# Three shared PSUM banks for builds and turns beside the attention; query and key weights multiplied once

**Profile.** The page is one execution under the profiler, slowest core; times in us unless marked ns, Lnnn a source line. Parts: engine busy times, 40 slices in busy tenths (PEclk is TensorE's granted clock), DMA queues, the critical chain, the costliest instruction groups (busy, mean ns, idle before and its releaser), DMA issues.

```text
span 6202.7 us, 111602 instructions
## 1 busy us (share of the span) xinstructions
PE 5145.4 (83%) x41944; PEld 3757.8 (61%) x41944; DVE 3786.7 (61%) x6063; ACT 2564.4 (41%) x4935; POOL 2334.7 (38%) x2152
## 2 busy tenths in 40 slices
PE   1199999758888888888888888875999999969997
PEld 0166666537777777777777777752555555536665
DVE  4688888566666666666666666645888888630001
ACT  0056666535555555555555555542222222100001
POOL 3212200037776776777777676630000000001110
PEclk6599999979999999999999999987999999869999
DMA  6246655346666666666666666662444444226664
GB/s 176 69 170 206 212 198 197 117 145 177 175 181 175 175 176 180 179 177 177 179 176 176 179 178 180 174 200 87 167 176 163 161 175 167 111 99 205 205 205 128
DMA packets 821660, 1047.25 MB, mean 169 GB/s; under 512 B 466783, under 2 KB 693588, under 8 KB 793796
## 3 DMA queue, kind: packets, MB, share of 16 engines
q1 hardware_dynamic: 730901, 887.57, 43.8%
q0 software_dynamic: 87488, 151.98, 11.5%
q10 hardware_dynamic: 2738, 0.54, 0.0%
HBM read 638.27 MB, written 414.22 MB: 170 GB/s over the span
## 4 chain that ended last, share of the span: by engine, by line
PE 74%; ACT 9%; DVE 8%; issue 4%; POOL 2%; DMA 2%; SPq 1%; DVEq 0%; POOLq 0%; ACTq 0%
PE psum L1387 58%; PE psum L1598 7%; PE psum L1641 3%; ACT R L1741 3%; PE psum L1619 3%; DVE R L865 3%; ACT H L1741 2%; PE psum L1674 2%; ACT HT L1741 1%; DVE H L865 1%; ACT X L1741 1%; POOL R L798 1%; ACT att L1741 1%; DVE lns L871 1%; POOL ACC L791 1%
## 5 line engine op out<-in xcount | busy, mean ns | idle before, releaser
L842 POOL DMA_INDIRECT G<-gather_table,cols_pc x908 | 999.7, 1101 | 557.4 <-issue 246.3
L1387 PE MATMUL psum<-R,HT 128*128 128x384 bf16 x6076 | 1085.2, 326 | 59.8 <-DVEq L1376 59.8
L842 POOL DMA_INDIRECT H<-gather_table,cols_pc x896 | 973.2, 1086 | 388.2 <-issue 246.7
L1387 PE MATMUL psum<-R 128*128 128x98 bf16 (+3 forms) x6858 | 991.2, 283 | 77.6 <-DVE R L865 56.5
L1741 ACT ACTIVATE H<-psum 128x512 f32<-128x512 f32 (+1 forms) x752 | 420.1, 559 | 1461.4 <-PE psum L1619 792.1
L1741 ACT ACTIVATE R<-psum 128x512 f32<-128x512 f32 (+3 forms) x1270 | 737.8, 582 | 608.3 <-PE psum L1641 302.0
L1310 DVE CUSTOM_DVE_ANT_0 R<-psum,R,att 128x512 f32<-128x512 f32 x451 | 338.6, 751 | 1030.0 <-PE psum L1387 1022.7
L1741 ACT ACTIVATE HT<-psum 128x784 bf16<-128x784 f32 (+2 forms) x1079 | 711.4, 678 | 388.8 <-PE psum L1387 336.8
L865 DVE TENSOR_TENSOR ACC<-ACC 128x1568 bf16<-128x1568 bf16 x896 | 830.2, 968 | 0.0
L1387 PEld LDWEIGHTS psum<-R,HT 128*128 128x128 bf16 x6076 | 567.0, 97 | 383.9 <-DVEq L1376 60.1
L1387 PE MATMUL psum<-R,l 128*128 128x512 f32 (+1 forms) x1647 | 729.9, 525 | 8.3 <-DMA R<-attr_parts 5.5
(11 more groups left out here) (235 smaller groups left out, 6918.5 us busy)
## 6 DMA issues: line engine op xcount, KB each, us to landing
weighted_blocks<-R SPq DMA_DIRECT2D x252, 512.0 KB
adjacency_blocks<-HT SPq DMA_DIRECT2D x74, 1568.0 KB, 5.9
ACC<-weighted_blocks SPq DMA_DIRECT2D x28, 3136.0 KB, 10.5
R<-weighted_blocks SPq DMA_DIRECT2D x28, 3136.0 KB, 10.4
HT<-adjacency_blocks SPq DMA_DIRECT2D x50, 1568.0 KB, 6.5
H<-local_dst_pairs SPq DMA_DIRECT2D x113, 512.0 KB
R<-attr_parts SPq DMA_DIRECT2D x451, 99.0 KB
weighted_blocks<-ACC SPq DMA_DIRECT2D x84, 512.0 KB
```

What stands on the lines that cost most here:

```text
L842: pool.indirect_dma_start(out=slot(p)[:, 0:F], out_offset=None, in_=table, in_offset=edge).then_inc(s_g[p // GR % 8], 16)
L1387: return nc.tensor.matmul(o, lhs_t, rhs, start=start, stop=stop)
```

**Old kernel.**

- median of the runs: 6202.88 us
- the profiled execution, its own time: 6204.46 us
- its span in the profile: 6202.7 us
- TensorE (PE) busy: 5145.4 us, 83%
- VectorE (DVE) busy: 3786.7 us, 61%
- ScalarE (ACT) busy: 2564.4 us, 41%
- GpSimd (POOL) busy: 2334.7 us, 38%
- attention groups (row L1310 of the page): 451

**Task.**

```python
q_all = x @ Wq.T + bq
k_all = x @ Wk.T + bk
v_all = x @ Wv.T + bv
e = edge_attr @ We.T
q = q_all[dst]
k = k_all[src] + e
v = v_all[src] + e
alpha = (q * k).sum(-1) * scale
amax = jax.ops.segment_max(alpha, dst, num_segments=N)
ex = jnp.exp(alpha - amax[dst])
denom = jax.ops.segment_sum(ex, dst, num_segments=N)
w = ex / denom[dst]
agg = jax.ops.segment_sum(v * w[:, None], dst, num_segments=N)
out = agg + x @ Wskip.T + bskip
...
# third layer: messages weighted by a number of each edge, summed by node, then a product
msgs = edge_values[:, None] * X[src]
AX = jax.ops.segment_sum(msgs, dst, num_segments=X.shape[0])
return jnp.einsum('nd,od->no', AX, W) + b
```

**Change tried.** Builds and turns of the loop no longer have banks of their own kind. A list `made` is laid out, in the order in which they are issued, and the c-th item uses bank 1, 2 or 7 by `c % 3`, and waits for the copy of item c - 3. The first turn of a pass stands, on TensorE, behind the queries' product and the turning of the gathered rows, and on ScalarE its copy stands behind the copy of the turned rows. Before the loop, the query weights are multiplied once with `C`, the scale is put on this product, and the biases become columns `cols[:, 7:8]` and `xbias`; `h`, turned, is then multiplied with the result, and the stage of products that made the queries is gone.

```diff
@@ -159,10 +159,11 @@
         cols = sb("cols", [P, 8])
         b2row = sb("b2row", [1, F])
         Wm = sb("Wm", [P, 7, P])
-        WT = sb("WT", [P, 4, P])
+        WT = sb("WT", [P, 3, P])
         C = sb("C", [P, FX])
         VX = sb("VX", [P, X1])
         VXT = sb("VXT", [X1, P])
+        xbias = sb("xbias", [X1, 1])
 
         r2b = R2[:, :].bitcast(bf16)
 
...
@@ -522,6 +523,19 @@
 
         STEPS = max(GN + 5, step_of_turn(NPRE - 1, NB - 1) + 1)
 
+
+        made = []
+        for step_ in range(STEPS):
+            made += [("build", 2 * step_ - 5)] * (2 * step_ - 5 in range(PRE_N))
+            made += [("turn", NB * i + g) for i, g in turns_in(step_)[0:1]]
+            made += [("build", 2 * step_ - 4)] * (2 * step_ - 4 in range(PRE_N))
+            made += [("turn", NB * i + g) for i, g in turns_in(step_)[1:2]]
+        number_of = {what: c for c, what in enumerate(made)}
+        assert len(made) == len(number_of) == PRE_N + PRE_T
+
+        def bank_beside(what):
+            return (1, 2, 7)[number_of[what] % 3]
+
         def place_of(t):
 
             return NB * (4 * (t // NB) + 3) + t % NB
...
@@ -1233,7 +1247,8 @@
                 at = slice(w0_ * P, (w0_ + n) * P)
                 rest = q_rem[:, b % 2, 0:n * P]
                 v.wait_ge(s_qh, 2 * b + 1)
-                tt(rest, psum[0:X1, 6 + b % 2, 0:n * P], QX3[:, 0, at], ALU.subtract).then_inc(s_qx, 1)
+                v.scalar_tensor_tensor(rest, psum[0:X1, 6 + b % 2, 0:n * P], xbias[:, 0:1], QX3[:, 0, at],
+                                       ALU.add, ALU.subtract).then_inc(s_qx, 1)
                 v.wait_ge(s_qx, 2 * b + 1)
                 step(v.tensor_copy(QX3[:, 1, at], rest))
                 tt(QX3[:, 2, at], rest, QX3[:, 1, at], ALU.subtract).then_inc(s_qx, 1)
...
@@ -1389,8 +1404,12 @@
 
             t.wait_ge(s_w, WEIGHTS)
             t.wait_ge(s_const, 1)
-            for k, m in enumerate((1, 2, 3, 4)):
+            for k, m in enumerate((2, 3, 4)):
                 nc.tensor.transpose(bank4(6)[:, k, :], Wm[:, m, :], ident[:, :])
+
+            mm(psum[:, 4, 0:FX], Wm[:, 1, :], C[:, :])
+            mm(psum[:, 4, FX:FX + 1], C[:, 0:F], cols[:, 3:4])
+            mm(psum[0:X1, 4, FX + 1:FX + 2], C[:, F:FX], cols[:, 3:4])
             nc.tensor.transpose(psum[0:X1, 5, 0:P], VX[:, :], ident[:, :]).then_inc(s_wt, 1)
 
             t.wait_ge(s_cmp, 1)
...
@@ -1558,28 +1577,34 @@
             t.wait_ge(s_btc, NB)
             transposes(1, lambda w: H[:, w, :])
             t.wait_ge(s_trc, 2 * NB)
-            products(1, lambda bank, w, n: mm(psum[:, bank, 0:n * P], WT[:, 0, :], HT[:, w * P:(w + n) * P]))
-            t.wait_ge(s_moc, 2 * NB)
             for b, (w0_, n) in enumerate(BLK):
                 if b >= 2:
                     t.wait_ge(s_qx, 2 * b - 3)
                     t.wait_ge(s_qh, 2 * b - 2)
-                mm(psum[:, 4 + b % 2, 0:n * P], C[:, 0:F], QT[:, w0_ * P:(w0_ + n) * P])
-                mm(psum[0:X1, 6 + b % 2, 0:n * P], C[:, F:FX], QT[:, w0_ * P:(w0_ + n) * P]).then_inc(s_q, 1)
+                mm(psum[:, 4 + b % 2, 0:n * P], C[:, 0:F], HT[:, w0_ * P:(w0_ + n) * P])
+                mm(psum[0:X1, 6 + b % 2, 0:n * P], C[:, F:FX], HT[:, w0_ * P:(w0_ + n) * P]).then_inc(s_q, 1)
             t.wait_ge(s_qx, 2 * NB)
             t.wait_ge(s_qh, 2 * NB)
             t.wait_ge(s_att, 1)
 
+            def wait_for_bank(c):
+
+                if c >= 3:
+                    kind, before = made[c - 3]
+                    t.wait_ge(s_we if kind == "build" else s_te, before + 1)
+
             def build_weighted(n):
 
                 beside = n < PRE_N
                 q, i = n // 4, n % 4
                 hs, hw = (hot_sa, hot_wa) if beside else (hot_s2, hot_w)
-                bank = 1 + n % 2 if beside else n % 3
+                bank = bank_beside(("build", n)) if beside else n % 3
                 if i == 0:
                     t.wait_ge(s_wo, q + 1)
-                if n >= 2:
-                    t.wait_ge(s_we, n - 1 if beside else max(PRE_N, n - 2))
+                if beside:
+                    wait_for_bank(number_of["build", n])
+                else:
+                    t.wait_ge(s_we, max(PRE_N, n - 2))
                 for k in range(4):
                     r = 4 * i + k
                     for part in range(3):
...
@@ -1592,10 +1617,11 @@
                 w0_, n = BLK[g]
                 if g == 0:
                     t.wait_ge(s_we, 16 * i + 16)
-                t.wait_ge(s_te, NB * i + g)
+                wait_for_bank(number_of["turn", NB * i + g])
                 o = blocks[i % 2].rearrange("p (c w) -> p c w", w=W)
+                bank = bank_beside(("turn", NB * i + g))
                 for j in range(n):
-                    last_ins = nc.tensor.transpose(bank4(7)[:, j, :], o[:, :, w0_ + j], ident[:, :])
+                    last_ins = nc.tensor.transpose(bank4(bank)[:, j, :], o[:, :, w0_ + j], ident[:, :])
                 last_ins.then_inc(s_tt, 1)
 
             for k in range(STEPS):
...
@@ -1620,8 +1646,6 @@
                     last_ins.then_inc(s_et, 1)
                 if 2 * k - 5 in range(PRE_N):
                     build_weighted(2 * k - 5)
-                for i, g in turns[0:1]:
-                    turn_beside(i, g)
                 if k - 1 in range(GN):
 
                     t.wait_ge(s_gt, k)
...
@@ -1640,6 +1664,8 @@
                     for j in range(GR):
                         last_ins = nc.tensor.transpose(bank4(0)[:, j, :], slot(GR * k + j)[:, 0:F], ident[:, :])
                     last_ins.then_inc(s_t, 1)
+                for i, g in turns[0:1]:
+                    turn_beside(i, g)
                 if 2 * k - 4 in range(PRE_N):
                     build_weighted(2 * k - 4)
                 for i, g in turns[1:2]:
...
@@ -1753,9 +1779,11 @@
             act.dma_start(b2row[:, :], b2.rearrange("(a n) -> a n", a=1)).then_inc(s_w, 16)
             act.wait_ge(s_w, WEIGHTS)
             act.wait_ge(s_wt, 1)
-            activation(cols[:, 7:8], cols[:, 3:4], ACT.Copy, scale=-SCALE)
+            activation(C[:, :], psum[:, 4, 0:FX], ACT.Copy, scale=-SCALE)
+            activation(cols[:, 7:8], psum[:, 4, FX:FX + 1], ACT.Copy, scale=-SCALE)
+            activation(xbias[:, :], psum[0:X1, 4, FX + 1:FX + 2], ACT.Copy, scale=-SCALE)
             activation(VXT[:, :], psum[0:X1, 5, 0:P], ACT.Copy)
-            activation(WT[:, :, :], bank4(6), ACT.Copy).then_inc(s_wtc, 1)
+            activation(WT[:, :, :], bank4(6)[:, 0:3, :], ACT.Copy).then_inc(s_wtc, 1)
 
             def layer_norm(l):
                 act.wait_ge(s_lnc, l + 1)
...
@@ -1830,11 +1858,6 @@
                     activation(o[:, w0_ * P:end], psum[:, 2 + b % 2, 0:end - w0_ * P], func, bias=bias,
                                accum_out=bsum[:, b:b + 1]).then_inc(s_moc, 1)
 
-            def use_products(use, o, func, bias, scale=1.0):
-                for b, (w0_, n) in enumerate(BLK):
-                    act.wait_ge(s_mo, use * NB + b + 1)
-                    activation(o[:, w0_ * P:(w0_ + n) * P], psum[:, 2 + b % 2, 0:n * P], func, bias=bias, scale=scale).then_inc(s_moc, 1)
-
             def batch_norm(l, func, scratch):
                 act.wait_ge(s_bnc, l + 1)
                 activation(scratch[:, 0:N], HT[:, 0:N], ACT.Square, bias=bns[:, 1:2], accum_out=bns[:, 2:3]).then_inc(s_bnq, 1)
...
@@ -1853,18 +1876,19 @@
 
             layer_norm(1)
             copy_blocks(1, HT)
-            use_products(1, QT, ACT.Identity, cols[:, 7:8], -SCALE)
             for b, (w0_, n) in enumerate(BLK):
                 act.wait_ge(s_q, b + 1)
-                activation(QX3[:, 0, w0_ * P:(w0_ + n) * P], psum[0:X1, 6 + b % 2, 0:n * P], ACT.Copy).then_inc(s_qh, 1)
-                activation(QT[:, w0_ * P:(w0_ + n) * P], psum[:, 4 + b % 2, 0:n * P], ACT.Copy).then_inc(s_qh, 1)
+                activation(QX3[:, 0, w0_ * P:(w0_ + n) * P], psum[0:X1, 6 + b % 2, 0:n * P], ACT.Identity,
+                           bias=xbias[:, 0:1]).then_inc(s_qh, 1)
+                activation(QT[:, w0_ * P:(w0_ + n) * P], psum[:, 4 + b % 2, 0:n * P], ACT.Identity,
+                           bias=cols[:, 7:8]).then_inc(s_qh, 1)
             act.wait_ge(s_att, 1)
             act.wait_ge(s_qd, 32 * NB)
             oldm, newm, dif, corr = (att[:, k, :] for k in range(4))
 
             def copy_weighted(n):
                 act.wait_ge(s_wb, n + 1)
-                units = bank4(1 + n % 2 if n < PRE_N else n % 3)[:, :, 0:J]
+                units = bank4(bank_beside(("build", n)) if n < PRE_N else n % 3)[:, :, 0:J]
                 if n < PRE_N:
                     m, i = n // 16, n % 16
                     if n == 0:
...
@@ -1886,7 +1910,7 @@
                 if g % 2 == 0 and c >= 4:
                     act.wait_ge(s_bst[c % 4], 16 * (c // 4))
                 at = g % 2 * 4 * P
-                activation(staged[c % 4][:, at:at + n], psum[:, 7, 0:n], ACT.Copy).then_inc(s_te, 1)
```

(29 more changed lines are left out.)

**Forecast.** The prediction took GpSimd's gathers, at about 2486 us, to limit the attention loop once TensorE's waits at the turns vanished. Its sum was 6202.9 - 265 (loop) - 12 (before the loop) = 5926 us, range 5865 to 6030 us.

**Effect.** The kernel now needs 3.4% less time.

The changed kernel took 5994.35 us (median of four runs, 5992.31 to 5997.99 us), the kernel before 6203.12 us beside it: a ratio of 0.9664, 95% interval 0.9647 to 0.9681. It is 208.8 us faster, inside the forecast range, but 68 us above the forecast of 5926 us. Its profiled execution took 5995.84 us, with a span of 5994.0 us. The lines have moved: L856 are the gathers, L1624 the turns beside the attention, L1665 the turning of the gathered rows, L1645 that of the exponentials, L1402 the products.

The account below looks back on a forecast made before the run.

Parts of the forecast that it names:

- That the turns' waits set the loop: Attention loop, TensorE: 479.6 of its 487 us not busy are turns waiting for ScalarE; these waits were expected to vanish.
- three banks and the later place together: Attention loop: an item waits for the third before it, the first turn stands two operations later; 479.6 us of waits vanish.
- That the gathers become the limit: Attention loop, GpSimd: gathers become the limit at about 2486 us, above the roughly 2310 us TensorE alone would need.
- The size of that limit: Attention loop: gathers wait for TensorE only 303.7 of 2790 us, limit about 2486 us; 265 us expected from the loop.
- longer gathers and leftover waits: Attention loop: denser overlap with VectorE and DMA queues lengthens some gathers, some waits stay; 40 us taken off the gain.
- The query stage: Before the loop, between the turning of h and the queries' second product: one stage of products goes, saving 12.5 us.
- The product of the weights at the start: At the kernel's start: the weights' product was claimed to cost about 1 us.
- The way to the other side: Attention loop: DMA-paced gathers stretch, ScalarE's later copy delays the exponentials' copy; loses some 30 us, 6220 us; slower by over 0.2%: 0.03.

**Why the prediction was right in its direction and 68 us short in its size.**

The main cause of the outcome: the turns' waits for ScalarE, 479.6 us on TensorE, were what set the attention loop (the weighted sums of gathered rows, with the third layer's builds and turns beside them), and they are gone; the loop then ran into GpSimd's gathers. Leaving out a quarter of the gathers moved the kernel before by 3 us (6195.7 against 6198.9 us) and the changed kernel by 209 us (5785.1 against 5994.4 us). That is the change of limit, shown on both sides.

**That the turns' waits set the loop: right.** The forecast said that the 479.6 us would vanish; in the changed kernel no turn waits for ScalarE.

**Which part does it: the forecast gave the credit to three banks and the later place together.** The later place alone, with one bank for all turns, cut the waits from 479.6 to 48.2 us and took 5952.8 us. The three banks alone left 336.7 us of waits and took 6012.2 us; there the gathers waited for TensorE for 48.6 us in place of 303.7. The third bank was not needed for the gain, and beside the later place it is a loss: with builds and turns in banks of their own again, the changed kernel took 5948.5 us, 46 us less than as changed.

**That the gathers become the limit: right.** TensorE waits 308.8 us for gathered rows after, and GpSimd's gathers with their gaps fill 2589 of 2605 us.

**The size of that limit: the step that failed.** The forecast put the gathers at 2486 us and allowed 40 us for longer gathers and leftover waits, for 265 us from the loop. The loop with its tail gave 164.5 + 29.1 = 193.6 us. From the first gather to the last, 303.7 us of waits for TensorE came down to 16.2, but the gathers became 82.7 us longer (1973.0 to 2055.7) and the gaps between them 40.5 us longer (493.0 to 533.5): 303.7 - 16.2 - 82.7 - 40.5 = 164.3 us. So 139.4 us came off the 303.7 where the forecast allowed 40. Two things were mis-sized.

First, gaps: behind every gather there is about 0.30 us until the next can start, and where a gather had to wait for TensorE, that gap was counted in the wait. With 133 more gaps now counted as such (1750 against 1617), they come back as 40.5 us; 303.7 us was never all to be had.

Second, the gathers' own time: a gather takes 0.94 us, and up to 2.62 us when it starts while one of VectorE's long bf16 operations runs (605 of 1804 do in the changed kernel, 522 in the one before). With the one-hot and weighting operations left out the mean fell from 1.140 to 0.956 us while the DMA engines were busier, so it is VectorE and not the queues; the forecast had named both. Of the 82.7 us, sharing the banks accounts for about 66: with the banks apart the same gathers took 1990.2 us. Behind the last gather the tail gave 29.1 us that the forecast had not counted.

The Trainium skill, in "SBUF — State Buffer", section "SBUF: two separate sides", tells of a cause of this kind: VectorE and GpSimd share a pair of ports that whichever starts first holds for its whole instruction, and a VectorE operation with two inputs in SBUF contends for it only with a GpSimd instruction that reads SBUF. The operations that stretch the gathers have both inputs in SBUF, and the gathers read their indices from SBUF. The trace agrees for a gather that starts second: it ends 0.82 us after the operation's end (1.71 us in place of 0.94 in one case looked at). It does not show the other direction: VectorE's 128x2048 operations took 1.22 us on the mean whether a gather was under way at their start (165) or not (59). The section "Who interferes with whom" of the same page says that `tensor_tensor` contends with GpSimd's reads, and infers that it leaves the writing of descriptors alone. For these gathers what is measured decides: such operations do cost, 0.18 us on the mean of all 1804. That the shared ports are the cause fits, but no run here separates it from another.

**The query stage: right in its stage, not shown in the whole time.** 12.5 us were forecast, 12.1 measured, from the turning of h to the second products. The stage was not run alone. The two nearest kernels, both with the later place and with banks apart, took 5948.5 us with the new stage and 5952.8 us with the old one, and the latter's four runs spread over 25 us. The product of the weights at the start was forecast to cost 1 us, and no loss is seen: that stage begins 1.1 us earlier than before.

**The way to the other side: not taken.** The forecast's worst case, gathers stretching with the queues' load and ScalarE's later copy holding back the exponentials, for 6220 us, did not come about; the gathers did stretch, but by 83 us against the 304 us of waits, and because of VectorE's operations.

**What to carry to other kernels.**

When a wait is taken off the engine that sets a loop, find what the next engine needs for the loop as a row without pauses: its busy time, plus the gap behind each instruction, and count a gap for every wait that will vanish, too. Where several copies by a slower engine free a buffer, look first whether the work can be issued later than the copy, before adding a buffer; here the order alone gave 246 us, and a third bank on top of it cost 46. Once GpSimd's gathers set the pace, VectorE's long bf16 operations are a cost of theirs: look which gathers start while one runs. Small shifts of order are worth measuring one by one.

**What the runs showed of the hardware.**

- A gather of 128 rows (one row of 128 f32 for each partition) holds GpSimd for 0.94 us, and the next starts 0.30 us behind it.
- A gather that starts while a bf16 TENSOR_TENSOR of VectorE runs (128x2048, 1.22 us, or 128x1568, 0.97 us) ends 0.82 us after that operation's end (the median). In the changed kernel 605 gathers do, with a mean of 1.49 us; a few end only behind the next operation too, 2.62 us at worst. A gather already under way when such an operation starts takes 0.94 us (198 gathers).
- So it matters when a gather starts: within 0.1 us of the start of the 1.22 us operation it took 1.97 us (47 gathers of the changed kernel), about 1.0 us into it 1.05 us (48 gathers). VectorE's operation itself takes 1.22 us whether or not a gather is under way at its start.
- A bf16 TENSOR_SCALAR of 128x2048 elements (0.76 us) lengthens some gathers as well. With the one-hot and weighting operations left out, the 151 gathers that overlap one and nothing else of these kinds have a mean of 1.07 us, 1.47 us at worst; the 1644 that overlap none have 0.94 us.
- With the later place of the turns alone, four runs spread over 25 us (5935.7 to 5961.2), the kernel before over 7 us in thirteen (6196.8 to 6203.5). Being limited by gathers does not explain that: the changed kernel spread over 6 us, and with its banks apart over 2.5 us.
